# Attention and mixture-of-experts kernel: a prologue without GpSimd arithmetic, tables by identity products, x transposed first, and 48 unread products at its head

**Trace summary.** One profiled execution on the slowest core, in us unless ns is written; L12 is line 12 of the kernel. 1 busy time (PEld: TensorE's weight loads), 2 busy tenths in 40 slices (PEclk: granted clock), 3 DMA queues, 4 the chain that ended last, 5 costly groups with the idle time before them and its releaser, 6 DMA issues.

```text
span 519.6 us, 7118 instructions
## 1 busy us (share of the span) xinstructions
PE 480.4 (92%) x2796; PEld 264.9 (51%) x2796; DVE 384.3 (74%) x578; ACT 216.6 (42%) x287; POOL 20.9 (4%) x39
## 2 busy tenths in 40 slices
PE   1569999999899999999989999998999999988987
PEld 1446545554335453544444546543555344767765
DVE  4656778779986996698569634997599599339755
ACT  2246534535354467245424443356543655010200
POOL 5600000000030000000000000000000000000000
PEclk9979999999899999999999999999999999999998
DMA  7500200020002002300050003000102010010101
GB/s 210 185 1 1 62 1 1 2 84 20 1 2 78 25 1 83 101 2 0 2 182 1 1 1 101 3 0 3 42 1 82 1 42 1 0 44 0 42 1 40
DMA packets 18401, 18.82 MB, mean 36 GB/s; under 512 B 4249, under 2 KB 15777, under 8 KB 18369
## 3 DMA queue, kind: packets, MB, share of 16 engines
q1 hardware_dynamic: 17088, 17.19, 10.7%
q10 hardware_dynamic: 1104, 1.05, 0.6%
q0 software_dynamic: 176, 0.14, 0.3%
HBM read 17.19 MB, written 1.11 MB: 35 GB/s over the span
## 4 chain that ended last, share of the span: by engine, by line
PE 68%; DVE 11%; DMA 6%; ACT 6%; issue 5%; SPq 3%; DVEq 0%; ACTq 0%
PE psum L969 23%; PE psum L1042 19%; PE psum L1057 17%; DMA w_raw<-in_L_xattn_Wkv_dram 3%; ACT probs L445 3%; PE psum L1074 3%; PE psum L1083 2%; SPq L275 2%; PE psum L1066 2%; DVE psum_acc L691 1%; DVE probs L677 1%; DMA rden_scratch<-rden_t 1%; DMA ctx_n<-in_ctx_dram 1%; PE psum L992 1%; DVE bn L592 1%
## 5 line engine op out<-in xcount | busy, mean ns | idle before, releaser
L445 ACT ACTIVATE probs<-psum 128x1024 f32<-128x1024 f32 x128 | 124.1, 1022 | 108.1 <-PE psum L1042 108.0
L1042 PE MATMUL psum<-queries,keys 32*128 32x512 f32 x1024 | 128.2, 613 | 6.2 <-ACT probs L445 5.3
L1057 PE MATMUL psum<-probs,v 128*64 128x512 f32 x512 | 125.2, 610 | 3.4 <-DVE probs L677 3.4
L677 DVE TENSOR_SCALAR probs<-probs 128x1024 f32<-128x1024 f32 x128 | 86.4, 694 | 54.9 <-ACT probs L445 54.0
L691 DVE TENSOR_TENSOR psum_acc<-psum_acc,probs 128x2048 f32<-128x2048 f32 x48 | 109.9, 2290 | 1.1
L1057 PEld LDWEIGHTS psum<-probs,v 128*64 128x64 f32 x512 | 31.3, 136 | 88.4 <-issue 85.7
L1042 PEld LDWEIGHTS psum<-queries,keys 32*128 32x128 f32 x1024 | 46.9, 184 | 52.6 <-issue 41.4
L969 PE MATMUL psum<-w_h,ctxT_h 128*128 128x256 f32 x128 | 38.7, 303 | 0.1
L969 PE MATMUL psum<-w_l,ctxT_h 128*128 128x256 f32 x128 | 36.2, 283 | 0.0
L969 PE MATMUL psum<-w_h,ctxT_l 128*128 128x256 f32 x128 | 36.2, 282 | 0.0
L415 ACT COPY v<-psum 128x512 f32<-128x512 f32 x32 | 18.8, 588 | 38.7 <-PE psum L969 38.6
(11 more groups left out here) (121 smaller groups left out, 532.5 us busy)
## 6 DMA issues: line engine op xcount, KB each, us to landing
rden_b<-rden_scratch SPq DMA_DIRECT2D x32, 128.0 KB, 2.9
w_raw<-in_L_xattn_Wkv_dram SPq DMA_DIRECT2D x14, 256.0 KB, 4.0
ctx_n<-in_ctx_dram SPq DMA_DIRECT2D x4, 512.0 KB, 5.8
W_nat<-in_L_ffn_W_dram SPq DMA_DIRECT2D x2, 1024.0 KB, 5.8
w_raw<-in_L_xattn_Wq_dram SPq DMA_DIRECT2D x7, 256.0 KB, 3.3
x_sb<-in_x_dram SPq DMA_DIRECT2D x2, 512.0 KB, 6.8
wo_sb<-in_L_xattn_Wo_dram SPq DMA_DIRECT2D x1, 1024.0 KB, 5.4
w_raw<-in_L_xattn_Wkv_dram ACTq DMA_DIRECT2D x2, 256.0 KB, 8.0
```

What stands on the lines that cost most here:

```text
L445: nc.scalar.activation(probs[c % SLOTS][:, 2 * i:2 * i + 2, :], psum[:, 2 * i:2 * i + 2, :], ACT.Exp, scale=SCALE).then_inc(exp_done, 1)
L677: nc.vector.tensor_scalar(chunk, chunk, E_MIN, E_MAX, ALU.max, ALU.min).then_inc(clipped, 1)
L1042: last = nc.tensor.matmul(psum[:, h, :], keys[u % 2][head_rows(h), f, j * PART:(j + 1) * PART], queries[u % 2][head_rows(h), f, :], start= ...
L1057: last = nc.tensor.matmul(psum[64 * h:64 * h + 64, 4 + i, :], v_sb[u % 2][:, j, (2 * i + h) * DHEAD:(2 * i + h + 1) * DHEAD], probs[c % SL ...
```

**Old kernel.**

| what | value |
|---|---|
| time, median of 3 runs | 522.68 us (520.61 to 523.24) |
| the profiled execution | 521.41 us, span 519.6 us |
| TensorE products busy | 480.4 us, 92% of the span |
| VectorE busy | 384.3 us, 74% |
| ScalarE busy | 216.6 us, 42% |
| GpSimd busy | 20.9 us, 4% |
| mean granted TensorE clock | 0.985 |

**Task.**

```python
x = x + xattn(layernorm(x), ctx, cos, sin, ...)
x = x + ffn(layernorm(x), wg, W, b)

# xattn: the latents are normalised a second time
q = layer_norm(latents) @ Wq
k, v = split(layer_norm(context) @ Wkv)
k = apply_rope(k, cos, sin)     # [x1*cos - x2*sin, x2*cos + x1*sin]
attn = softmax(clip(q @ k.T * scale, -11, 11))
out = (attn @ v) @ Wo + bo

# ffn: each token goes to its best expert, up to a capacity
idx = argmax(softmax(x @ wg)); out = gate * (x @ W[idx].T + b[idx])
```

**Patch.** GpSimd no longer splits weights or widens tables. ScalarE makes the high parts of the first unit's weights and VectorE the low parts. Each table is made by 16 products with the identity, each placing 32 columns of the narrow table at one of four groups of 32 partitions; they go to banks 4 and 5 and not through the list of fills. The x transposes stand ahead of the keys' projection, and VectorE's splits of x ahead of its rope products. 48 products of the identity with itself, which nothing reads, stand ahead of TensorE's first transpose. The bias addition on GpSimd waits for the third normalisation on VectorE instead of the second.

```diff
--- before.py
+++ after.py
@@ -54,8 +54,7 @@
     W_v = W.rearrange("e (t p) h -> p (e t) h", p=PART)
 
 
-    FILLS = [("cos", 0), ("sin", 0),
-             ("k1", 0, 0), ("k2", 0, 0), ("q", 0, 0), ("q", 0, 1), ("v", 0, 0), ("cos", 1), ("sin", 1),
+    FILLS = [("k1", 0, 0), ("k2", 0, 0), ("q", 0, 0), ("q", 0, 1), ("v", 0, 0),
              ("k1", 0, 1), ("k2", 0, 1), ("v", 0, 1), ("v", 0, 2), ("v", 0, 3),
              ("q", 1, 0), ("q", 1, 1), ("k1", 1, 0), ("k2", 1, 0), ("v", 1, 0), ("v", 1, 1),
              ("k1", 1, 1), ("k2", 1, 1), ("v", 1, 2), ("v", 1, 3)]
@@ -163,7 +162,6 @@
         ctx_n = [over("ctx_n0", [PART, ST, DIM], attn_space), over("ctx_n1", [PART, ST, DIM], wo_space)]
         x_n = [over("x_n0", [PART, NTB, DIM], attn_space + 8192), over("x_n1", [PART, NTB, DIM], attn_space + 12288)]
         cs_nat = over("cs_nat", [PART, 2, ST, HALF], probs_space + 2 * 8192)
-        cs_wide = over("cs_wide", [PART, 2, ST, 4, HALF], acc_space)
 
         x_1n = [over(f"x_1n{n}", [PART, NTB, DIM], xT_space[n]) for n in range(BATCH)]
         x_1T = [over(f"x_1T{n}", [PART, KT, N], xT_space[n] + 4096) for n in range(BATCH)]
@@ -185,7 +183,7 @@
         wk_loaded, bo_loaded = sem("wk_loaded"), sem("bo_loaded")
         tail_loaded, wo_loaded = sem("tail_loaded"), sem("wo_loaded")
         W_loaded = [sem(f"W_loaded{n}") for n in range(2)]
-        consts_made, cs_widened = sem("consts_made"), sem("cs_widened")
+        consts_made, table_made, table_copied = sem("consts_made"), sem("table_made"), sem("table_copied")
         dve_step, pool_step = sem("dve_step"), sem("pool_step")
         var_ready, std_ready, rstd_ready = sem("var_ready"), sem("std_ready"), sem("rstd_ready")
         shift_made, act_normed, dve_normed = sem("shift_made"), sem("act_normed"), sem("dve_normed")
@@ -333,27 +331,11 @@
                 for n, v in enumerate((lat_g, lat_b, ctx_g, ctx_b)):
                     pool.dma_start(lng[:, n, :], v.rearrange("(k p) -> p k", p=PART)).then_inc(consts_loaded, 16)
             pool.dma_start(bo_b[:, :], bo.rearrange("(o n) -> o n", o=1).broadcast_to([PART, DIM])).then_inc(bo_loaded, 16)
-            def split_first(c):
-                nc.gpsimd.tensor_copy(split_weights(w_h, c), raw_weights(c)).then_inc(w_high[c], 1)
-                pool.wait_ge(w_high[c], 1)
-                nc.gpsimd.tensor_tensor(split_weights(w_l, c), raw_weights(c), split_weights(w_h, c).bitcast(FP32),
-                                        ALU.subtract).then_inc(w_low[c], 1)
-
             def add_bias(n):
                 for t in range(n * NTB, (n + 1) * NTB):
                     last = nc.gpsimd.tensor_tensor(x_sb[:, t, :], x_sb[:, t, :], bo_b[:, :], ALU.add)
                 last.then_inc(bias_added, 1)
 
-            pool.wait_ge(wk_loaded, 16)
-            split_first(1)
-
-            pool.wait_ge(cs_loaded, 32)
-            for n in range(2):
-                nc.gpsimd.tensor_copy(cs_wide[:, n, :, :, :],
-                                      cs_nat[:, n, :, :].unsqueeze(2).broadcast_to([PART, ST, 4, HALF])).then_inc(cs_widened, 1)
-            pool.wait_ge(w_loaded, 32)
-            split_first(0)
-            split_first(2)
             nc.gpsimd.memset(ones_b[:, :], 1.0).then_inc(consts_made, 1)
             then(nc.gpsimd.memset(upper_b[:, :], 0.0))
             nc.gpsimd.affine_select(out=upper_b[:, :], in_=upper_b[:, :], compare_op=ALU.is_ge, fill=1.0, base=0,
@@ -362,7 +344,7 @@
                 last = nc.gpsimd.memset(rank_w[:, e:e + 1], float(E - e))
             last.then_inc(consts_made, 1)
             pool.wait_ge(bo_loaded, 16)
-            pool.wait_ge(dve_normed, 2)
+            pool.wait_ge(dve_normed, 3)
             add_bias(0)
             pool.wait_ge(dve_normed, 6)
             add_bias(1)
@@ -402,9 +384,15 @@
                     wait_emptied(act, "turn", g)
                 nc.scalar.copy(high, full[:, i % 2, :]).then_inc(turned_high, 1)
 
-            def copy_table(dst, name, h):
-                src = wait_filled(act, name, h)
-                nc.scalar.copy(dst[:, h * BANK:(h + 1) * BANK], src).then_inc(empties((name, h)), 1)
+            def copy_table(n):
+
+                act.wait_ge(table_made, n + 1)
+                dst = sinT if n % 2 else cosT
+                nc.scalar.copy(dst[:, (n // 2) * BANK:(n // 2 + 1) * BANK], psum[:, 4 + n % 2, :]).then_inc(table_copied, 1)
+
+            def high_first(c):
+                act.wait_ge(wk_loaded if c == 1 else w_loaded, 16 if c == 1 else 32)
+                nc.scalar.copy(split_weights(w_h, c), raw_weights(c)).then_inc(w_high[c], 1)
 
             def copy_q(w, f):
                 src = wait_filled(act, "q", w, f)
@@ -471,17 +459,20 @@
             act.dma_start(cs_nat[:, 1, :, :], sin_v).then_inc(cs_loaded, 16)
             act.dma_start(w_raw[:, 0, :, :], Wq_v[:, :, 0:QW]).then_inc(w_loaded, 16)
             act.dma_start(w_raw[:, 2, :, :], Wkv_v[:, :, 1, 0:QW]).then_inc(w_loaded, 16)
+            high_first(1)
             roots(1, slice(0, ST // 2))
             normalise_ctx((2, 3), 1)
+            high_first(0)
             act.wait_ge(consts_loaded, 64)
+            roots(2, slice(ST // 2, ST))
             scale_turned(0, 0)
             scale_turned(0, 1)
-            roots(2, slice(ST // 2, ST))
-            copy_table(cosT, "cos", 0)
-            copy_table(sinT, "sin", 0)
+            copy_table(0)
+            copy_table(1)
             scale_turned(0, 2)
             scale_turned(0, 3)
             roots(3, slice(ST, GR))
+            high_first(2)
             copy_q(0, 0)
             copy_q(0, 1)
             normalise_ctx((6, 7), 2)
@@ -493,10 +484,10 @@
                     if u == 0:
                         if j == 0:
                             copy_v(0, 0)
+                            copy_table(2)
+                            copy_table(3)
                             for g in range(4, TURNS):
                                 scale_turned(0, g)
-                            copy_table(cosT, "cos", 1)
-                            copy_table(sinT, "sin", 1)
                         if j == 1:
                             copy_v(0, 1)
                             high_weights(1, 0)
@@ -804,27 +795,27 @@
 
             ctx_stats(0, 0, 0)
             add_eps(slice(0, ST // 2)).then_inc(var_ready, 1)
+            low_weights(0, 1)
             inverse_std(slice(0, ST // 2), 1)
             make_shift(slice(0, ST // 2))
             normalise_ctx(0, (0, 1), 0)
             x_stats(0, ST // 2)
             add_eps_twice(slice(ST // 2, ST)).then_inc(var_ready, 1)
-            low_turned(0, 0)
             inverse_std(slice(ST // 2, ST), 2)
             normalise_x(0, ST // 2)
+            low_turned(0, 0)
             low_turned(0, 1)
             ctx_stats(0, 1, ST)
             add_eps(slice(ST, GR)).then_inc(var_ready, 1)
+            low_weights(0, 0)
             low_turned(0, 2)
-            wait_emptied(dve, "cos", 0)
-            wait_emptied(dve, "sin", 0)
-            rope_products(0, 0, "k1")
             low_turned(0, 3)
-            rope_products(0, 0, "k2")
-            rope_sums(0, 0)
+            dve.wait_ge(table_copied, 2)
+            rope(0, 0)
             inverse_std(slice(ST, GR), 3)
             make_shift(slice(ST, GR))
             normalise_ctx(0, (4, 5), ST)
+            low_weights(0, 2)
 
             for u in range(UNITS):
                 w = u + 1
@@ -834,8 +825,7 @@
                         for g in range(4, TURNS):
                             low_turned(0, g)
                     if u == 0 and j == 1:
-                        wait_emptied(dve, "cos", 1)
-                        wait_emptied(dve, "sin", 1)
+                        dve.wait_ge(table_copied, 4)
                         rope(0, 1)
                         low_weights(1, 0)
                     if u == 0 and j == 2:
@@ -969,19 +959,29 @@
                     last = nc.tensor.matmul(dst, a, m, start=(n == 0), stop=(n == len(terms) - 1))
                 return last
 
-            def table(name, h):
-                dst, done = fill(name, h)
-                pe.wait_ge(cs_widened, 1 if name == "cos" else 2)
+            def table(n):
+
+                if n < 2:
+                    pe.wait_ge(cs_loaded, 32)
+                else:
+                    pe.wait_ge(table_copied, n - 1)
                 for t in range(4):
-                    last = nc.tensor.transpose(dst[:, t * PART:(t + 1) * PART],
-                                               cs_wide[:, 0 if name == "cos" else 1, 4 * h + t, :, :].rearrange("p h f -> p (h f)"),
-                                               ident[:, :])
-                last.then_inc(done, 1)
+                    for h in range(4):
+                        last = nc.tensor.matmul(psum[HALF * h:HALF * h + HALF, 4 + n % 2, t * PART:(t + 1) * PART],
+                                                cs_nat[:, n % 2, 4 * (n // 2) + t, :], ident[:, :], start=True, stop=True)
```

(21 more changed lines are left out.)

**Predicted.** TensorE was taken as late and slow in the first 46 us and as the bound afterwards; -5.0, -3.9, -1.5, +1.3 and +1.0 sum to -8.1 us, giving 514.5 us, range 510.5 to 518.0.

**Effect.** The kernel now needs 1.0% less time.

The changed kernel takes 515.82 us (median of 4 executions, 514.42 to 517.09) against 521.64 us before: 5.8 us less, a ratio of 0.9897 with the 95% interval 0.9858 to 0.9936. The time lies inside the forecast range; the forecast gain was 8.1 us.

What follows compares the result with a forecast made beforehand.

Steps and rivals of the forecast that it cites:

- Both projections at 2.4 GHz: Keys' and queries' products in the first 46 us: both run at 2.4 GHz instead of 1.2 GHz, -5.0 us.
- The x work off the path: x transposes and splits go ahead of the keys' products; about 1.1 of 5.0 us between the projections stays, -3.9 us.
- The keys' products earlier: Start of the keys' products: near 18.9 us, as GpSimd no longer slows VectorE and the late head eats part, -1.5 us.
- Given back: Costs in the prologue: Exp table load after the scores, +1.3 us, and two-pass table products ahead of the second context half, +1.0.
- The 1.3 us for the Exp table load: ScalarE's Exp table load of 1.28 us now falls after the scores, given back as +1.3 us.
- Together -8.1 us: Sum of the gains and the costs given back in the first 46 us: -8.1 us.
- The shift should reach the end.: After the prologue: what follows is bound by TensorE, so the shift of 8.1 us should reach the kernel's end.

**Why the prediction was right, and where it was not.**

The main cause of the measured gain of 5.8 us (ratio 0.9897) is that x is transposed ahead of the keys' projection, with VectorE's splits of x ahead of its rope products. With that order alone, GpSimd's work kept and no head, the kernel took 513.42 us against 521.04 before (0.9875, interval 0.9798 to 0.9953): within the noise as much as the whole change. With that order undone in TensorE and all the rest of the change kept it took 521.12 us (1.0012, interval 0.9978 to 1.0045).

The mechanism: in the old order the x transposes, their scaling and splitting stood between the keys' and the queries' products. TensorE waited 3.7 to 4.3 us there in the profiled executions, and the queries' products then ran at 1.2 GHz in two of the four (5.47 us for twelve), for a part of them in a third (4.36) and at 2.4 GHz in one (3.02). In the new order x is ready when the keys' products end. The wait is 1.87 us in the changed kernel, whose keys' products end at 21.33 us. With the order alone they run mostly at half pace and end at 26.09, there is no wait, and the queries' products take over the clock that the keys' products raised.

Taken point by point, the prediction said:

- **Both projections at 2.4 GHz, -5.0 us.** The size held in the profiles: 5.46 + 5.47 us became 2.97 + 3.07, -4.9. The cause did not. The prediction gave it to the 48 head products and to waits of under 1.5 us behind them. The head ended at 14.25 us, as forecast (14.5), and the longest wait was 1.87 us. But put alone ahead of the old order these products gained nothing (522.78 us, 1.0033): the clock fell in the 4.8 us before the keys' products. Without them the changed kernel was no slower (514.51 us, 0.9859): the transposes and tables, done without a pause from 11.14 us on, raised the clock by themselves ahead of the keys' products, which took 3 us. The Trainium skill says it in "TensorE: Matmul & The Clock Gate", Part 1: "the default state is throttled, and activity releases the throttle." The traces agree, and they show that useful products release it as well as the head's do.
- **The x work off the path, -3.9 us.** The 5.0 us between the keys' and queries' products became 1.87, so -3.1. The queries' products waited for a rope product (the turning of the keys by cosine and sine), whose reading frees their bank, a wait that the forecast did not name.
- **The keys' products earlier, near 18.9 us, -1.5.** They start at 18.36, 2.0 us earlier. VectorE's product of 128x4 took 1.10 us beside a GpSimd subtraction and ended with it, and 0.16 us without GpSimd at work; in the old kernel with the head alone, where it fell behind that subtraction, it took 0.16 us as well. The Trainium skill, "GPSIMD Engine Reference", section 8, says that GpSimd shares its interfaces to the memory with VectorE and that they contend when a VectorE instruction has two inputs there, as this product has; the traces agree. The end of the prologue hardly feels this: with GpSimd kept and the order alone changed, the first scores start 2.9 us behind the changed kernel (30.00 us) and the second ones 0.9 us (35.37), since the longer tables of the next step give the rest back.
- **Given back, +2.3 us.** From the first to the second scores it is 7.30 us instead of 5.37, so +1.9, but not for the reasons given. The 1.3 us for the Exp table load were no cost of the change: it starts 0.76 us behind the first scores' start in the kernel before and 0.83 us in the changed one. The table products take 1.93 us for 0.87 (+1.1, forecast +1.0); a wait of 0.67 us for ScalarE's copy of the second table (32.68 to 33.35 us) and transposes of 1.09 us for 0.87 make up the rest.
- **Together -8.1 us.** The second scores start 8.06 us earlier. In part this is luck: the terms were off by 0.1, 0.8, -0.5 and -0.4 us, which cancel, and both sides are single executions.
- **"The shift should reach the end."** This is the step that failed: 8.1 us were forecast and 5.8 measured, and 4.3 were left at the end of the two profiled executions. Three things were seen in its place, each in single executions.
  - The load of the seventh unit's weights queues behind one of 1 MB. In the changed kernel's profiled execution that load took 8.26 us from issue to landing, against 6.50 before, and the lower clock behind the wait cost 1.6 us more: 8.1 us of lead became 4.45. This was the slowest of the four executions. In the changed kernel without its head the load took 6.39 us and the wait was 2.74, but the scores behind it were again slow (3.58 us). With the 1 MB load moved ahead in both kernels the wait is gone, and the change is worth 6.3 us by the medians (7.2 by the ratios); the noise of these runs does not tell this from 5.8 or 8.1.
  - The kernel before has not one price. The same old prologue, profiled again in the kernel with the moved load, got its queries' products at 2.4 GHz (3.02 us, second scores at 38.88 instead of 42.50). The forecast took both projections at 1.2 GHz from a single execution, the dear draw; against the cheap one the lead at the second scores is 4.4 us (38.88 - 34.44). In one set of executions of the kernel before one took 516.28 us at a mean granted clock of 0.997, and another 523.61 us at 0.971.
  - The kernel's last 48 products, the same in every run, took 12.79 us in the profile of the kernel before, 13.65 in that of the changed kernel and 11.16 to 14.05 over all eight profiles.

How often each draw comes was not measured, so the 2.3 us between forecast and measurement are not split among the three. Nor was GpSimd's absence tried without the rest, and single profiles do not show whether the head keeps the clock up in more executions: with it the queries' products took 3.03 and 3.07 us, without it 4.62. With the order undone the profiled execution, the fastest of ten, still had its second scores 3.0 us ahead of the kernel before; where the other executions lost this no profile shows.

**What to carry to other kernels.**

Where products run at half pace behind a wait, look first for the order that removes the wait: here that alone brought a gain as large as the whole change's, and products that nobody reads brought none where the wait stayed. Before a clock term goes into a sum, ask whether the same stretch shows the same pace in a second execution. A lead from the prologue is only safe at the end if the waits on the way, such as a small urgent load queued behind a large one that has time, do not vary by as much as the lead. And before a loss seen in one profile is taken for the cause, look for it in the profiles of the other runs: the longest wait here stood in one of six.

**What the runs showed of the hardware.**

The granted clock reads 1.00 at the start whatever the pace is. Two stretches of the changed kernel's head (us, PE busy and count, granted clock, DMA share, GB/s):

```profile
3.00:4.00 1.00, 1.00 (x7) 1.00 0.95 225
...
5.50:6.00 0.50, 0.50 (x7) 1.00 0.77 184
```

Seven half products in 1.00 us and then seven in 0.50: the clock doubled between them (they start 0.21 us apart up to 4.96 us and 0.11 apart from 5.15 on), while TensorE worked without a pause from 1.60 us on, and the column shows nothing of it. At the start of a kernel the distance between products tells the clock.

The length of a wait alone did not tell whether the clock falls. It fell behind 1.87 us in the changed kernel without its head (products of 512 columns 0.43 us apart from 23.58 us on) and stayed up behind the same wait with the head. It was down behind 3.70 us in the kernel before, and up behind 3.69 us in the same prologue with the 1 MB load moved.

ScalarE's first work is now a copy, and a second table load of 1.28 us stands between that copy and the square root (at 7.01 us); the kernel before had one load ahead of it. The variance is ready at 7.76 us, so this load holds the square root back by some 0.5 us, to 8.31; in the kernel before, where the variance came at 8.62, it started at 8.66. Nothing of it is felt here, since the first transposes wait for the head until 14.25 us.
